# Small parameters loaded by GpSimd instead of ScalarE, and another order of VectorE's LayerNorm statistics

## What was changed

GpSimd's instruction stream issues the 17 small loads: nine before it waits for the weights, eight after it has copied them and before its first LayerNorm row. ScalarE issues none of them. VectorE makes chunk 0's coefficients before it takes chunk 1's statistics; from chunk 2 on the order is as before, statistics of c ahead of the coefficients of c - 1.

```diff
--- before.py
+++ after.py
@@ -91,6 +91,7 @@
 ROW_AT["mixer_w1"] = (ROW_W, MH * 17 * 2)
 ROW_AT["mixer_w2"] = (ROW_W + MH * 17 * 2, MH * 17 * 2)
 ROW_N = ROW_W + 2 * MH * 17 * 2
+SMALL, EARLY = [n for n, (_, k) in ROW_AT.items() if k <= NH], 9
 
 
 def constants():
@@ -558,10 +559,17 @@
                 pool.wait_ge(S("pool_seq"), seq[0])
 
 
+            def rows_of(names):
+                for name in names:
+                    a, n = ROW_AT[name]
+                    pool.dma_start(PRM[:, a:a + n], flat(t[name]).to_broadcast([128, n])).then_inc(S("prm"), 16)
+
+            rows_of(SMALL[:EARLY])
             pool.wait_ge(S("w_in"), 16 * 6)
             for k, (wt, part) in enumerate(((w_qry, 0), (w_qry, 1), (w_key, 0), (w_key, 1))):
                 last = pool.tensor_copy(qk_c[:, k, :, :], wt[:, :, 1:9, part].rearrange("n h w -> n w h"))
             last.then_inc(S("qk_c"), 1)
+            rows_of(SMALL[EARLY:])
 
             for c in range(XC):
                 pool.wait_ge(S("ln_coef"), c + 1)
@@ -994,9 +1002,6 @@
             act.dma_start(v_t, t["V"]).then_inc(S("ffn_in"), 16)
             act.dma_start(s("gamma"), t["gamma"].unsqueeze(1)).then_inc(S("ffn_in"), 16)
             act.dma_start(s("beta"), t["beta"].unsqueeze(1)).then_inc(S("ffn_in"), 16)
-            for name, (a, n) in ROW_AT.items():
-                if n <= NH:
-                    act.dma_start(PRM[:, a:a + n], flat(t[name]).to_broadcast([128, n])).then_inc(S("prm"), 16)
             root(ln_r[:, 0:XR], row_var[:, 0:XR], "eps_c")
             for c in range(XC):
                 act.wait_ge(S("ln_coef"), c + 1)
@@ -1228,11 +1233,13 @@
             link(dve.tensor_reduce(s("wm"), w_t, AX.X, ALU.add))
             link(TS(s("wm"), s("wm"), 1.0 / W, None, ALU.mult))
             TS(w_t, w_t, s("wm"), None, ALU.subtract).then_inc(S("w_centred"), 1)
-            for c in range(XC):
-                if c + 1 < XC:
-                    dve.wait_ge(S(f"x_in{c + 1}"), 16)
-                    ln_moments(c + 1, x_h, range(XR), row_var)
-                ln_coefs(c, "ln_coef")
+            ln_coefs(0, "ln_coef")
+            for c in range(1, XC):
+                dve.wait_ge(S(f"x_in{c}"), 16)
+                ln_moments(c, x_h, range(XR), row_var)
+                if c > 1:
+                    ln_coefs(c - 1, "ln_coef")
+            ln_coefs(XC - 1, "ln_coef")
 
             def lows(v):
                 return v.rearrange("n w (q h) -> n w q h", h=8)[:, :, 0::3, :]
```

## The computation

```python
def _ln_c(v, eps=1e-6):
    m = jnp.mean(v, axis=-1, keepdims=True)
    s = jnp.var(v, axis=-1, keepdims=True)
    return (v - m) / jnp.sqrt(s + eps)

def codano_forward(x, key_w, key_skip_w, ...):     # x: the LayerNorm's result, 128 tokens of 128x128
    tokens_norm = instance_norm(tokens, norm1_g, norm1_b)
    k = fno_layer(tokens_norm, key_w, key_skip_w, key_skip_b, (Hs, Ws))   # truncated 2D spectra
    q = fno_layer(tokens_norm, query_w, query_skip_w, query_skip_b, (Hs, Ws))
    v = fno_layer(tokens_norm, value_w, value_skip_w, value_skip_b, (H, W))
    ...                                            # attention, projection, two mixer layers

x = x + _L0_conv_ref(_ln_c(x), ...)
t = _to_tokens(x)
t = t + _L0_ffn_ref(_ln_t(t), W, V, gamma, beta)   # W x, BatchNorm, y = sigmoid(wx_t + V y)
```

## The kernel as it stood

| | before |
|---|---|
| time, median of 3 | 428.48 us (425.14 to 433.96) |
| span of the profiled execution | 424.2 us |
| VectorE busy | 338.0 us (80%) |
| GpSimd busy | 213.0 us (50%) |
| ScalarE busy | 229.5 us (54%) |
| TensorE busy | 349.7 us (82%), mean granted clock 0.961 |

### One profiled run, no edit

How to read it: one execution, slowest core, us unless ns; L and a number is a source line. 1 busy time by engine, 2 the same in 40 slices (tenths; PEclk the granted TensorE clock), 3 DMA queues, 4 the chain that set the end, 5 groups by cost and what they waited for, 6 DMA issues and landing times.

```text
span 424.2 us, 7190 instructions
## 1 busy us (share of the span) xinstructions
PE 349.7 (82%) x2415; PEld 273.7 (65%) x2415; DVE 338.0 (80%) x995; ACT 229.5 (54%) x511; POOL 213.0 (50%) x261
## 2 busy tenths in 40 slices
PE   0289979997794899998999778878888789999950
PEld 0289965974352899987988748634454446767950
DVE  2999762766896967469999686999999759899991
ACT  0498851801023388545655125767886789899000
POOL 1389960000002699399892107887886579900000
PEclk9999999999998699999999969899999999999995
DMA  8999998999805000089799880142232500000998
GB/s 215 249 291 319 288 284 191 220 218 379 339 0 199 2 0 2 2 100 116 91 174 119 100 99 2 46 156 100 101 103 107 192 2 0 2 0 0 276 287 234
DMA packets 62999, 59.42 MB, mean 140 GB/s; under 512 B 5792, under 2 KB 55376, under 8 KB 60912
## 3 DMA queue, kind: packets, MB, share of 16 engines
q1 hardware_dynamic: 43232, 50.24, 40.0%
q0 software_dynamic: 16512, 8.39, 16.2%
q10 hardware_dynamic: 3216, 0.30, 0.7%
HBM read 38.84 MB, written 16.94 MB: 131 GB/s over the span
## 4 chain that ended last, share of the span: by engine, by line
DVE 34%; PE 32%; POOL 12%; DMA 6%; issue 5%; SPq 4%; ACT 4%; DVEq 0%; POOLq 0%; ACTq 0%
PE PS L632 30%; POOL BIG L569 8%; DVE SML L1196 6%; DVE BIG L1337 5%; DVE BIG L1529 4%; DVE BIG L1546 3%; SPq L511 3%; DMA BIG<-in_x 3%; DVE BIG L1613 3%; POOL BIG L588 2%; DMA BIG<-BIG 2%; PE PS L636 2%; DMA BIG<-xn_rows 2%; DVE BIG L1429 1%; DVE BIG L1425 1%
## 5 line engine op out<-in xcount | busy, mean ns | idle before, releaser
L632 PE MATMUL PS<-CST,BIG 128*128 128x128 f32 (+6 forms) x994 | 123.0, 312 | 13.1 <-ACT BIG L1004 4.5
L632 PEld LDWEIGHTS PS<-CST,BIG 128*128 128x128 f32 (+1 forms) x994 | 110.2, 193 | 28.8 <-DVE BIG L1529 8.3
L582 POOL COPY BIG<-BIG 128x512 f32<-128x512 f32 x24 | 29.9, 1291 | 79.2 <-DMA BIG<-xn_rows 75.3
L632 PE MATMUL PS<-BIG 128*128 128x128 f32 (+2 forms) x450 | 53.8, 368 | 5.9 <-DVE BIG L1337 5.4
L1196 DVE BATCH_NORM_STATS2 SML<-BIG 128x6 f32<-128x128 f32 x256 | 53.5, 279 | 5.8 <-DMA BIG<-in_x 4.4
L636 PEld LDWEIGHTS PS<-CST,BIG 128*128 128x128 f32 (+1 forms) x326 | 41.6, 183 | 19.5 <-issue 12.4
L632 PEld LDWEIGHTS PS<-BIG 128*128 128x128 f32 (+2 forms) x450 | 40.6, 168 | 16.7 <-issue 8.7
L636 PE MATMUL PS<-CST,BIG 128*128 128x128 f32 (+1 forms) x326 | 49.0, 291 | 2.5 <-ACT SML L400 1.4
L632 PE MATMUL PS<-BIG,SML 128*128 128x256 f32 (+4 forms) x230 | 48.8, 415 | 0.0
L400 ACT ACTIVATE BIG<-PS 128x512 f32<-128x512 f32 (+3 forms) x59 | 32.2, 569 | 26.0 <-PE PS L632 21.0
L569 POOL TENSOR_SCALAR BIG<-BIG,SML 128x128 f32<-128x128 f32 x84 | 40.3, 498 | 9.0 <-DVE SML L1216 9.0
(11 more groups left out here) (218 smaller groups left out, 487.3 us busy)
## 6 DMA issues: line engine op xcount, KB each, us to landing
xn_rows<-BIG SPq DMA_DIRECT2D x8, 1024.0 KB, 9.4
BIG<-xn_rows SPq DMA_DIRECT2D x8, 1024.0 KB, 9.2
BIG<-in_x POOLq DMA_DIRECT2D x8, 1024.0 KB, 11.0
BIG<-rs_rows SPq DMA_DIRECT2D x8, 1024.0 KB, 4.7
out_x<-BIG SPq DMA_DIRECT2D x32, 256.0 KB, 3.6
BIG<-wy_rows SPq DMA_DIRECT2D x16, 192.0 KB, 5.8
BIG<-BIG SPq DMA_DIRECT2D x16, 192.0 KB, 8.0
BIG<-in_L_conv_mixer_w SPq DMA_DIRECT2D x2, 544.0 KB, 9.1
```

The source lines that it names most:

```text
L582: pool.tensor_copy(x_mix[:, g % MIX_RING], columns(g)).then_inc(S("x_mix_pool"), 1)
L632: return pe.matmul(o, l, rhs, start=start, stop=stop, **k)
```

## Measured

Change in run time: +0.75%.

| | before | after |
|---|---|---|
| time, median of 21 runs | 427.03 us | 431.3 us |
| ratio, 95% interval | | 1.0075 (1.0050 to 1.0101) |
| span of the profiled execution | 424.2 us | 434.5 us |
| mean granted TensorE clock in it | 0.961 | 0.933 |
| GpSimd's run of 68 LayerNorm rows starts at | 26.70 us | 29.43 us |

The change costs 0.75%, which is 427.03 x 0.0075 = 3.2 us. The ratio is formed from the fast runs of both kernels alone, so it is less than that of the two medians (4.3 us, 1.010), and the profiled execution after is one of the slow ones (436.8 us), so that its span is no measure of the change. The first 65 us are what is compared here, and they are 2.96 us longer (64.85 - 61.89).

A forecast was written before the change was run, and what follows sets the result against it. The prediction took GpSimd's LayerNorm rows to bound the first 60 us. The removed part gained nothing and the added part cost 0.9 us: 428.5 + 0.9, about 429.4 us, predicted as 429.5 us, range 425 to 438.

The forecast's parts named there:

- GpSimd's LayerNorm rows bound the first 60 us.: First 60 us: GpSimd's LayerNorm rows were said to carry the chain of waits from 26.70 to 60.00 us without a gap.
- The removed part is not on the path.: 17 DMA issues off ScalarE: first root an estimated 3.5 us sooner, GpSimd's chunk 0 near 14 us, but that gain ends at once.
- The added part costs GpSimd 17 x 1.1 us, 0.9 us at the end.: GpSimd's 17 small loads at 1.1 us each, ahead of its LayerNorm rows: run of 68 rows 0.9 us later than 26.70.
- The strongest way to slower: Each issue holds GpSimd 2.07 us, chunks 17.4 us late, time 446 us; slower by over 2% had chance 0.11.
- Chunk 1 can't start before about 22.3 us, chunk 2 not before 26.7.: GpSimd's LayerNorm chunks: chunk 1's coefficients follow chunk 2's statistics, which wait for the load landing at 17.65 us.
- within 2%: Whole kernel: the time changes by no more than 2% either way, chance 0.86.

## Review

### Why the prediction missed the cause and still held the time

**The main cause.** The kernel is 0.75% slower (431.3 us, ratio 1.0075, 1.0050 to 1.0101) because GpSimd now issues nine small loads from 1.28 us on, while chunk 0 of x and the weights are being handed in and fetched. From 3 to 7 us the DMA engines fell from 96% to 58% busy and from 257 to 178 GB/s; chunk 0 let VectorE start at 10.18 in place of 8.79 us, and the loads of W, V, gamma and beta then held VectorE for another 1.32 us, until beta landed at 15.4 us in place of 11.2. Beta's is the wait that ends last. From there on VectorE hands chunk after chunk to GpSimd, whose unbroken run of 68 rows started 2.73 us later (29.43 against 26.70), and the transforms behind it 2.96 us later. With the nine early issues moved behind the copies and all else as in the change, VectorE started at 8.21 us, the 68 rows at 26.88 us, and the ratio was 1.0027 (0.9993 to 1.0062). That early issues delay the loads and the rows is shown; that this is all of the 3.2 us is not (see what stays open).

**"GpSimd's LayerNorm rows bound the first 60 us."** Right from 26.70 us on in the kernel before; ahead of that the chain of waits runs through a load of x and VectorE's work, and there the loss arose. The end of that stage moved with the start of the 68 rows in every trace, 34.8 to 35.6 us behind it, as 61.89 to 64.85 us with 26.70 to 29.43 us here. But in the changed kernel the chain of waits no longer runs through those rows: it runs through 288 matmuls of TensorE from 28.95 to 64.18 us. The two kept pace: TensorE's last matmul of the stage ended 1.3 us behind GpSimd's last row there (64.16 against 62.88), and 1.2 us behind it before (61.21 against 60.00).

**"The removed part is not on the path."** Right in its outcome. ScalarE's first root came 2.25 us sooner (14.14 in place of 16.39), not the 3.5 us estimated, GpSimd began chunk 0 at 16.70 in place of 17.76 us, not near 14, and then waited 4.77 us for chunk 1. With the root at 12.19 us, in the kernel without early issues, nothing was gained either. The reason given was half of it: it named the third chunk's load, landing at 17.65 us, as what held VectorE. VectorE had in fact worked without a gap since chunk 0 landed at 8.79 us and was free only at 17.64 us, so that the two ended together. The chain of waits names one of them. Whoever reads the busy rows beside it sees that the start at 8.79 us is what counts, and that anything that delays this load delays all.

**"The added part costs GpSimd 17 x 1.1 us, 0.9 us at the end."** This step failed, in size and in kind. One issue holds GpSimd for about 0.53 us, not 1.1: the estimate came from issues of 1024 KB loads, where these write 0.5 to 8 KB. The nine were out by 6.3 us, not 10.4, but the copies behind them waited for the weights until 10.70 us; all 17 were out by 16.3 us, not 20.6, and GpSimd then waited for VectorE. What they cost was not GpSimd's time but the other engines' loads, a term that the sum did not have. The strongest way to slower that was named, issues of 2.07 us each and 446 us, did not occur.

**"Chunk 1 can't start before about 22.3 us, chunk 2 not before 26.7."** As lower bounds they held (25.00 and 29.43 us). But the sum asked only when GpSimd would be ready, and had no term for VectorE's coefficients coming later than before. That chunk 1's coefficients "now" follow chunk 2's statistics is a misreading: they did so before the change too.

**The number.** 429.5 us and the range 425 to 438 held the 431.3 us, and "within 2%" came out. But 0.9 us were forecast over 428.5 where 3.2 us over 427.03 were measured, so the range held it by its width and not by the mechanism: that was luck.

**The other half of the change.** VectorE's new order neither costs nor brings time while the root is early: with the old order put back and the loads left on GpSimd, the 68 rows started at 29.33 us and the ratio was 1.0061 (1.0014 to 1.0108). Alone, with the loads left on ScalarE, the new order costs: VectorE idled 2.95 us for the root, the rows started at 29.17 us, ratio 1.0055 (1.0019 to 1.0092).

**What stays open.** How GpSimd's issues slow the others is not shown. Their own packets do not account for it: up to 12 us they took 1.8% of the DMA engines' time, and those engines were idle more, not less. An issue beside them got longer on ScalarE (W: 1.89 against 0.49 us), but that is not all: SyncE's issue of chunk 0 took 0.88 us in both kernels, and the chunk landed 8.8 us after it in place of 7.4. The Trainium skill, "DMA: Bandwidth & Descriptors", section "Issuing engines are not separate DMA queues", says that loads issued by any of these engines end on the same 16 DMA engines and interleave, and that issuing from several only saves the issuing engine's time. By that rule the move should save ScalarE's time and leave the rest as it was; the trace agrees with the saving (ScalarE's last issue ended at 7.9 in place of 15.1 us), but the loads of the other engines did not stay as they were: VectorE started 1.4 to 2.1 us later for chunk 0 with nine early issues. Here the measurement decides.

Nor is it shown that the loads make up all of the 3.2 us. The delay of the transforms behind LayerNorm does agree with the times: 2.96 us and 3.2 us for the change, 2.48 us and 2.6 us (ratio 1.0061) with VectorE's old order put back, 2.56 us and 2.4 us (ratio 1.0055) with its new order alone. But from 70 to 80 us TensorE's granted clock was 0.79 in the change and 0.76 with the old order put back, against 1.00 before, without early issues and with the new order alone, and those two finished the transforms 6.1 and 5.7 us later than before (83.43 and 82.95 against 77.30 us). With one trace of each kernel it stays open whether that belongs to the change or to the execution.

### What to carry to other kernels

Before small loads are moved to another queue, see which large load the first consumer waits for, and keep GpSimd's own DMA issues out of the time in which it is handed in and fetched: here nine issues of 0.53 us each cost 2.7 us, and 0.2 us when they came after the weights. A small load can be the one that counts: VectorE waited for beta, 0.5 KB, because it centres W ahead of chunk 1's statistics. To centre W later was not tried. A chain of waits that names a load is to be read beside the waiting engine's rows: where the engine was busy until the same moment, the path runs through its work and back to the first load. And an issue that comes off an engine's stream brings nothing unless something on the path waits for that engine.

### What the runs showed of the hardware

GpSimd's issue of a small load took 0.54 to 0.60 us, the first one 0.74 us, against 0.44 to 0.49 us for most of ScalarE's. The first alone, issued at 1.28 us, raised ScalarE's issue of W from 0.44 to 1.17 us and VectorE's start from about 8.4 to 9.54 us. The Trainium skill, "DMA: Bandwidth & Descriptors", section "SWDGE vs HWDGE vs iDMA", calls the hardware's generation of descriptors the one with the faster setup; the durations here agree, by about 0.1 us for each issue.

A small load made 144 packets on average when ScalarE issued it (its queue had 2448 fewer in all after the 17 had moved) and 32 when GpSimd did (544 more in GpSimd's queue).

The new order, where ScalarE and GpSimd get chunk 1 late, also leaves TensorE without work: it idled 5.42 us ahead of 28.95 us in the change, and its granted clock was then 0.51 on average from 28 to 35 us, so almost all of that stretch at the lower of its two levels, 1.2 and not 2.4 GHz. With the old order put back TensorE idled 0.36 us ahead of 28.81 us, and the clock was 1.00 there. The windows' row of the change and then of the kernel with the old order:

```profile
28.00:35.00 7.00, 6.05 (x29) 6.08 (x30) 6.66 (x35) 5.62 (x14) 6.08 (x15) 0.51 1.05 291
```

```profile
28.00:35.00 7.00, 6.64 (x59) 6.46 (x58) 6.67 (x35) 7.00 (x18) 5.98 (x15) 1.00 1.05 291
```

It cost little in this stage: TensorE did 29 matmuls in that stretch against 59 and then worked without a pause to 64.16 us, but it had caught up when GpSimd's last row was done: the transforms started 2.0 us behind GpSimd's next instruction in both kernels (62.83 to 64.85, 62.41 to 64.37).
